# Opening sums of the tree scan computed a block ahead, the normalisation spread over steps, and 128 extra columns in odd steps

### Which function is being tuned?

```python
d = jnp.sum(adj, axis=-1)
dinv = jnp.where(d != 0, 1.0 / jnp.where(d != 0, d, 1.0), 0.0)
norm_adjT = jnp.swapaxes(adj, 1, 2) * dinv[:, :, None]
def step(h, i):
    x = jnp.take(h_e, i, axis=1)
    row = jnp.take(norm_adjT, i, axis=1)
    x_par = jnp.einsum('bj,bjd->bd', row, h)
    iou = x @ W_ioux.T + b_ioux + x_par @ W_iouh.T + b_iouh
    r, z = jnp.split(iou, 2, axis=1)
    r, z = (jax.nn.sigmoid(r), jax.nn.sigmoid(z))
    hc = jnp.tanh(x @ W_coux.T + b_coux + x_par * r @ W_couh.T + b_couh)
    h_new = z * x_par + (1.0 - z) * hc
    h = jax.lax.dynamic_update_slice(h, h_new[:, None, :], (0, i, 0))
    return (h, None)
...
x = _layernorm(x + scan_result, axis=-1)
```

### What does the change do?

The products of a span's opening sums (`tiled`) are moved into the last four steps of the span before, with the rows of its last block left out by the mask; that block's part is added by 16 matmuls (`cross`) against a matrix that ScalarE prepares in earlier steps (`widen`). The products are turned with their accumulation in PSUM (`turn_ahead`), in the gate banks that are free. Adding the kept input goes to GpSimd (`add_kept`, steps 4 and 5 of the next block), the statistics to VectorE in steps 5 to 7, the reciprocal root to GpSimd in step 0 of the block after, the scaling to ScalarE in steps 3 to 5 of that block (`normalise`). Only the last block is normalised after the scan. TensorE gets a dummy matmul of 128 columns between the z gate and the candidate in odd steps that have no other work there. The diff is cut: renamed banks, semaphores and the DMA queue's new order are left out.

```diff
+        def side(span, p):
+            return (span + p) % 2
+        def gate_column(banks, span, n):
             p, s = divmod(n, S)
-            return ps[:, banks[p % 2], s * B:(s + 1) * B]
+            return ps[:, banks[side(span, p)], s * B:(s + 1) * B]
+        def opening(span):
+            free = 1 - side(span, 0)
+            return R[free], Z[free], C, CORR
...
+            def widen(span, b):
+                q, at = divmod(b, FOUR)
+                nc.scalar.activation(cross_mat(span, q)[:, :, at], crossing[:, span - 1], ACT.Copy,
+                                     scale=same_graph[:, b, 0:1]).then_inc(cross_ready, 1)
+            def normalise(block, g):
+                part = result[:, block % BLOCKS, g]
+                at = block % BLOCKS
+                act.wait_ge(shift_ready, block + 1)
+                nc.scalar.activation(part, part, ACT.Identity, bias=shift[:, at, g:g + 1],
+                                     scale=rstd[:, at, g:g + 1]).then_inc(normed, 1)
+            def take_tiled(span, g):
+                act.wait_ge(base_done, span * NG + g + 1)
+                if g == NG - 1:
+                    act.wait_ge(turned_ahead, span)
+                nc.scalar.copy(base_rows[:, 0], ps[:, (TURN, CORR)[g % 2], :]).then_inc(rows_even, 1)
+            widened = {1: {s: (s,) if s < 4 else (8 + s,) for s in range(S)}, 2: {0: (4, 5), 1: (6, 7)}, 3: {0: (8, 9), 1: (10, 11)}}
+            normalised = {3: (0, 1), 4: (2,), 5: (3,)}
...
+                    if ahead_of:
+                        for b in widened.get(p, {}).get(s, ()):
+                            widen(span + 1, b)
+                    if block > 1:
+                        for g in normalised.get(s, ()):
+                            normalise(block - 2, g)
+                    if ahead_of and n > SPAN - NG:
+                        take_tiled(span + 1, n - SPAN + NG - 1)
+                if ahead_of:
+                    take_tiled(span + 1, NG - 1)
+                    lay_rows(span * BLOCKS + BLOCKS - 1, BLOCKS - 1)
+            for g in range(NG):
+                normalise(LAST - 1, g)
...
+            def add_kept(block, half):
+                groups, at = slice(2 * half, 2 * half + 2), block % BLOCKS
+                alone(pool, consts["identity_in"])
+                pool.wait_ge(kept_in, 16 * (block + 1))
+                alone(pool, consts["identity_in"])
+                pool.wait_ge(h_nm_ready, 2 * block + half + 1)
+                nc.gpsimd.tensor_tensor(result[:, at, groups], result[:, at, groups], h_nm[:, at, groups],
+                                        ALU.add).then_inc(added, 1)
+            def reciprocal_root(block):
+                at = block % BLOCKS
+                alone(pool, consts["identity_in"])
+                pool.wait_ge(moments_ready, block + 1)
+                nc.gpsimd.tensor_tensor(mv[:, at, :, 1], mv[:, at, :, 1], consts["eps"][:, 0:NG],
+                                        ALU.add).then_inc(var_eps, 1)
+                pool.wait_ge(var_eps, block + 1)
+                nc.gpsimd.tensor_tensor(rstd[:, at], mv[:, at, :, 1], consts["minus_half"][:, 0:NG],
+                                        ALU.pow).then_inc(rstd_ready, 1)
...
+                    if s == 0 and block > 1:
+                        reciprocal_root(block - 2)
+                    if s in (4, 5) and block:
+                        add_kept(block - 1, s - 4)
+                    if span + 1 < P // SPAN:
+                        for part in cuts.get(n, ()):
+                            alone(pool, consts["identity_in"])
+                            pool.wait_ge(crossing_in, 16 * 2 * (P // SPAN - 1))
+                            cut_edges(nc, adj_span, adj, keep, span + 1, part, span_cut)
...
+            def measure(block, groups):
+                at = block % BLOCKS
+                dve.wait_ge(added, 2 * block + groups[-1] // 2 + 1)
+                for g in groups:
+                    one = nc.vector.bn_stats(stats[:, at, g, :], result[:, at, g, :])
+                one.then_inc(stats_ready, 1)
+            def gather(block):
+                at = block % BLOCKS
+                dve.wait_ge(stats_ready, 2 * (block + 1))
+                for g in range(NG):
+                    one = nc.vector.bn_aggr(mv[:, at, g, :], stats[:, at, g, :])
+                one.then_inc(moments_ready, 1)
+            def shifts(block):
+                at = block % BLOCKS
+                dve.wait_ge(rstd_ready, block + 1)
+                nc.vector.scalar_tensor_tensor(out=shift[:, at], in0=mv[:, at, :, 0], scalar=-1.0, in1=rstd[:, at],
+                                               op0=ALU.mult, op1=ALU.mult).then_inc(shift_ready, 1)
+            def norm_step(block, s):
+                if s == 2 and block > 1:
+                    shifts(block - 2)
+                if s == 5 and block:
+                    measure(block - 1, (0, 1))
+                if s == 6 and block:
+                    measure(block - 1, (2, 3))
+                if s == 7 and block:
+                    gather(block - 1)
...
+                    if span:
+                        dve.wait_ge(opened, (span - 1) * NG + g + 1)
+                        nc.vector.tensor_tensor(sums[:, :, graphs], ps[:, opening(span)[g], :].rearrange("p (b i) -> p i b", i=SPAN),
+                                                inverse_fm[:, :, graphs], ALU.mult).then_inc(sums_ready if g == NG - 1 else base_read, 1)
+                        continue
...
+                        norm_step(span * BLOCKS + p, s)
...
-                for p in range(BLOCKS):
-                    block = span * BLOCKS + p
-                    dve.wait_ge(h_nm_ready, 2 * (block + 1))
-                    dve.wait_ge(kept_in, (span + 1) * BLOCKS * 16)
-                    nc.vector.tensor_tensor(result[:, p], result[:, p], h_nm[:, p], ALU.add).then_inc(added, 1)
-                    dve.wait_ge(added, block + 2)
-                    for g in range(NG):
-                        one = nc.vector.bn_stats(stats[:, p, g, :], result[:, p, g, :])
-                    one.then_inc(stats_ready, 1)
-                dve.wait_ge(stats_ready, (span + 1) * BLOCKS)
-                nc.vector.memset(spare[:], 0.0)
-                for p in range(BLOCKS):
-                    for g in range(NG):
-                        one = nc.vector.bn_aggr(mv[:, p, g, :], stats[:, p, g, :])
-                    one.then_inc(moments_ready, 1)
-                for p in range(BLOCKS):
-                    dve.wait_ge(rstd_ready, span * BLOCKS + p + 1)
-                    for g in range(NG):
-                        one = nc.vector.tensor_scalar(result[:, p, g, :], result[:, p, g, :], mv[:, p, g, 0:1],
-                                                      rstd[:, p, g:g + 1], ALU.subtract, ALU.mult)
-                one.then_inc(normed, 1)
+            at = LAST % BLOCKS
+            dve.wait_ge(kept_in, 16 * (LAST + 1))
+            dve.wait_ge(h_turned, LAST + 3)
+            nc.vector.tensor_tensor(result[:, at].rearrange("p g d -> p (g d)"), result[:, at].rearrange("p g d -> p (g d)"),
+                                    ps[:, TURN, :], ALU.add).then_inc(added_last, 1)
+            dve.wait_ge(added_last, 1)
+            for g in range(NG):
+                one = nc.vector.bn_stats(stats[:, at, g, :], result[:, at, g, :])
+            one.then_inc(stats_ready, 2)
+            gather(LAST)
+            shifts(LAST - 1)
+            dve.wait_ge(rstd_ready, LAST + 1)
+            for g in range(NG):
+                one = nc.vector.tensor_scalar(result[:, at, g, :], result[:, at, g, :], mv[:, at, g, 0:1],
+                                              rstd[:, at, g:g + 1], ALU.subtract, ALU.mult)
+            one.then_inc(normed_last, 1)
...
+            def tiled(span, g, bank):
+                for k in range(NG):
+                    for c in range(FOUR):
+                        b = g * GB + k * FOUR + c
+                        one = nc.tensor.matmul(ps[c * SPAN:(c + 1) * SPAN, bank, k * P:(k + 1) * P],
+                                               adj_span[:, b, :], X[:, b, :], start=True, stop=True)
+                one.then_inc(base_done, 1)
...
+            def turn_ahead(span, g):
+                pe.wait_ge(rows_even, 2 + (span - 1) * NG + g + 1)
+                if g == NG - 2:
+                    pe.wait_ge(hc_ready, span * SPAN)
+                for k in range(NG):
+                    one = nc.tensor.matmul(ps[:, opening(span)[g], k * P:(k + 1) * P], base_rows[:, 0, k * P:(k + 1) * P], identity[:],
+                                           start=k == 0, stop=False, skip_group_check=True)
+                if g == NG - 2:
+                    one.then_inc(turned_ahead, 1)
+            def cross(span, q):
+                pe.wait_ge(cross_ready, span * FOUR * FOUR)
+                for g in range(NG):
+                    one = nc.tensor.matmul(
```

(142 more changed lines are left out.)

95 lines of the change are left out of this document (34 added, 61 removed).

### What does the profiler show before the change?

One profiled execution on the slowest core, in us unless ns is written; L12 is line 12 of the kernel. 1 busy time (PEld: TensorE's weight loads), 2 busy tenths in 40 slices (PEclk: granted clock), 3 DMA queues, 4 the chain that ended last, 5 costly groups with the idle time before them and its releaser, 6 DMA issues. The chain is left out here.

```text
span 1159.6 us, 24642 instructions
## 1 busy us (share of the span) xinstructions
PE 998.6 (86%) x8413; PEld 656.4 (57%) x8413; DVE 856.1 (74%) x2855; ACT 505.2 (44%) x1254; POOL 546.6 (47%) x809
## 2 busy tenths in 40 slices
PE   8999999999999999995949972589868878986883
PEld 4565656565565656563737862456545645654551
DVE  3667777777777787776456999577887887788886
ACT  3444444444444444443316767533424423342441
POOL 2233534333343534343016655655736745573662
PEclk9999999999999999997988995586999988699997
DMA  5012110202011110100003005405443352544331
GB/s 166 3 40 61 39 41 17 74 10 74 20 56 32 38 44 15 57 15 10 14 29 54 2 14 189 186 3 125 119 143 106 76 141 75 120 116 142 70 79 48
DMA packets 74543, 77.22 MB, mean 67 GB/s; under 512 B 30705, under 2 KB 52529, under 8 KB 73905
## 3 DMA queue, kind: packets, MB, share of 16 engines
q1 hardware_dynamic: 73553, 75.14, 24.3%
q10 hardware_dynamic: 864, 0.49, 0.1%
HBM read 60.03 MB, written 11.38 MB: 62 GB/s over the span
## 5 line engine op out<-in xcount | busy, mean ns | idle before, releaser
L456 POOL TENSOR_TENSOR zh<-z,h 128x512 f32<-128x512 f32 x64 | 96.7, 1510 | 218.4 <-ACT z L391 218.4
L595 DVE TENSOR_TENSOR n<-n,z 128x512 f32<-128x512 f32 x80 | 71.6, 895 | 51.5 <-ACT n L401 51.2
L585 DVE SCALAR_TENSOR_TENSOR n_pre<-ps,b_hh,r 128x512 f32<-128x512 f32 x80 | 59.6, 745 | 65.4 <-ACT r L389 65.4
L389 ACT ACTIVATE r<-ps,b_rz 128x512 f32<-128x512 f32 x80 | 55.0, 687 | 118.5 <-PE ps L731 118.4
L1750 POOL TENSOR_TENSOR hn<-hn,far 128x256 f32<-128x256 f32 (+7 forms) x116 | 87.9, 758 | 13.0 <-DVE hn L1840 13.0
L391 ACT ACTIVATE z<-ps,b_rz 128x512 f32<-128x512 f32 x80 | 55.0, 687 | 82.3 <-PE ps L735 82.3
L1695 ACT ACTIVATE ps<-ps,bias 128x64 f32<-128x64 f32 x128 | 37.2, 290 | 106.4 <-PE ps L1896 106.4
L686 PEld LDWEIGHTS ps<-h,w_hh 128*128 128x128 f32 x256 | 48.6, 190 | 61.2 <-issue 61.2
L731 PE MATMUL ps<-agg_sb,w_both 128*128 128x512 f32 x160 | 83.0, 600 | 0.0
L733 PE MATMUL ps<-agg_sb,w_both 128*128 128x512 f32 x160 | 81.7, 592 | 0.0
L735 PE MATMUL ps<-agg_sb,w_both 128*128 128x512 f32 x160 | 81.7, 592 | 0.0
(11 more groups left out here) (228 smaller groups left out, 2525.1 us busy)
## 6 DMA issues: line engine op xcount, KB each, us to landing
coefs<-near_coefs SPq DMA_DIRECT2D x16, 320.0 KB, 6.8
coefs<-near_coefs SPq DMA_DIRECT2D x16, 288.0 KB, 7.0
h_in<-in_x_fm SPq DMA_DIRECT2D x16, 256.0 KB, 3.9
x_rows<-in_x_nm SPq DMA_DIRECT2D x16, 256.0 KB, 4.1
adj<-in_adj_nm SPq DMA_DIRECT2D x16, 256.0 KB, 3.0
X<-in_x_nm SPq DMA_DIRECT2D x8, 512.0 KB, 4.0
inverse_fm<-inverse_by_node SPq DMA_DIRECT2D x4, 1024.0 KB, 9.2
coefs<-near_coefs SPq DMA_DIRECT2D x16, 256.0 KB, 6.9
```

Of the source, the lines that this page charges most:

```text
L456: nc.gpsimd.tensor_tensor(zh[:, s, :], z[:, s, :], src[:, s, :], ALU.mult).then_inc(zh_ready, 1)
L585: nc.vector.scalar_tensor_tensor(out=n_pre[:, s, :], in0=ps[:, HN[s], :], scalar=b_hh[:, 2:3], in1=r[:, s, :], op0=ALU.add, op1=ALU.mult). ...
L595: nc.vector.tensor_tensor(n[:, s, :], n[:, s, :], z1[:, s, :], ALU.mult).then_inc(n_scaled, 1)
```

### How fast was the old version?

| what | value |
|---|---|
| time, median of 3 runs (lowest to highest) | 1158.76 us (1157.07 to 1159.28) |
| the profiled execution's own time | 1161.37 us |
| its span in the trace | 1159.6 us |
| its mean granted TensorE clock | 0.923 |
| busy share of the span: PE, DVE, POOL, ACT | 86%, 74%, 47%, 44% |

### What did the forecast say?

The prediction took the scan as a chain of 128 steps with three boundaries between spans and a tail. From 1159 us, less 36 (boundaries), 10 (tail) and 6 (clock), plus 16 (VectorE) and 10 (GpSimd), it forecast 1133 us, range 1115 to 1150.

### What happened to the run time?

The edit saved 1.1% of the run time.

The changed kernel takes 1146.05 us, median of 4 runs (1142.45 to 1147.91), against 1158.74 us for the kernel before on the same chip (4 runs): a ratio of 0.9893, with a 95% interval of 0.9868 to 0.9917. It is faster, by about 12.7 us, half of the 26 us that were forecast. What follows accounts for these 16.1 us.

A forecast was written before the change was run, and what follows sets the result against it.

The forecast's parts named there:

- The boundaries: Three pauses between spans, 18.3 us each from last candidate to next first gate: about 6.3 us each after, 36 us saved.
- The tail: After the last span, 19.9 us before: one block's normalisation of four stays, estimated at 10 us, another 10 us saved.
- VectorE's pieces in the steps: Statistics 0.87 us, aggregation and shifts about half a microsecond a block: 1.1 us a block lengthening, 16 us over 15 blocks.
- GpSimd's pieces: Addition and root in the steps, some 2.7 us a block: about a quarter delays a step, 10 us added.
- ScalarE's pieces: ScalarE's added work inside the steps: fits gaps, as do the 128 dummy columns, with no time added.
- The clock: Granted clock, 0.84 in the third span and 1.00 in the fourth: shorter pauses and denser work bring back about 6 us.
- The way to slower that was named: VectorE's and GpSimd's added 4 us a block wholly on the chain, 60 us against 46 saved: 1173 us; slower: chance 0.09.

### Why was the prediction right in direction and twice too large?

The main cause: taking the opening sums and the normalisation out of the three boundaries and the tail saved 37 us where 46 were forecast (60.1 to 32.5 us and 18.9 to 9.3 us in the profiled executions), and the steps of the scan gave 22.7 us of it back (320.2 to 342.9 us) where 20 net of the clock were forecast. Leaving the normalisation out of the steps shortened them by 15.6 us and the kernel by about 17 us, so two thirds of what was given back goes with the normalisation: about 11 us as longer steps at full clock, the rest as more time at half clock.

- **The boundaries, forecast at 36 us saved: the step that failed.** The prediction sized what stays of a boundary at 6.3 us: 3 up to the first sum operation, 2.8 for the four, 0.5 to the gate. Measured at the first boundary: 5.0, 3.3 and 1.2 us, and 27.6 us saved in all. The 3 us counted no turns of the opening sums on TensorE behind the last candidate; with those two sets left out a boundary shrank by 1.17 us. The four operations came 0.9 us apart, paced by the cross matmuls of TensorE and not by their own 0.7 us. The gate stood behind 16 matmuls of the gates of x on TensorE.
- **The tail, forecast at 10 us saved**: 9.6 us measured. One block's normalisation stays, of four.
- **VectorE's pieces in the steps, forecast at 16 us.** With them left out the steps shrank by 10.5 us, about half of it by less half clock. The prediction took the operation after the tanh as always behind them. It put aggregation and shifts together at about half a microsecond a block; with the shift alone left out, the steps in which it stands were 5.3 us shorter in sum.
- **GpSimd's pieces, forecast at 10 us.** GpSimd and ScalarE together account for the remaining 5 us of the 15.6.
- **Put at nothing: ScalarE's pieces, said to fit gaps.** The widening of the cross matrix stood ahead of the next node's sigmoid. It lengthened the steps from nodes 8, 16 and 24 of the first three spans by 0.09, 0.38 and 0.57 us, 3.1 us in all, and not those of the fourth span, which has none.
- **Not counted at all: TensorE's work for the next span in a span's last steps.** With the normalisation out, the last two steps of the first three spans were still 5.1 us longer in sum than before, and the last span was back at its old length. Leaving all turns of the opening sums out of the changed kernel, of which one set of 1.16 us stands between z gate and candidate in each of these steps, made the last two steps 1.0 us a span shorter; the rest was not taken apart.
- **The clock, forecast at 6 us given back: the second step that failed.** Time at half clock inside the steps went up, from 58 to 78 us. The steps that touched half clock (24 before, 30 after) were longer than the mean of the same step at full clock by about 12 us in sum before and 14 to 16 us after, depending on which executions give the full-clock mean. So the clock took 2 to 4 us more in place of giving 6 back, and about 20 of the 22.7 us are there at full clock; the 77 of the 124 steps that ran at full clock in both kernels grew by 13.9 us. Taking the 128 dummy columns out again left time (ratio 0.9908 against 0.9893, intervals overlapping) and half-clock time (77 us) as they were, so as far as these runs show the dummies did fit gaps.

The sum in the terms of the forecast: 8.4 us missing at the boundaries, 0.4 at the tail and 2.7 us more in the steps (22.7 against 26 less 6), against 1.5 us gained at the start. That takes the forecast of -26 to the -16.1 of the profiled executions, to a tenth; the medians lie 12.7 us apart. Inside the steps two misses nearly cancel: less growth at full clock than the 26 us forecast, and the 6 us of clock that did not come. The way to slower that was named, all added work on the chain, did not come: about 4 us a block were added on VectorE and GpSimd, and about 1 us a block, clock included, lengthened the scan.

What stays open is why the half-clock stretches come where they do. Single executions of the variants had between 34.5 and 78 us of them, and the least were those without the shift, without VectorE's part or without any of the normalisation. Busy time of the changed kernel before and in one such stretch:

```profile
868.00:879.00 11.00, 9.37 (x168) 6.66 (x160) 9.61 (x44) 5.63 (x22) 8.37 (x17) 1.00 0.16 28
879.00:886.00 7.00, 6.87 (x86) 5.08 (x86) 5.80 (x23) 3.43 (x12) 5.01 (x9) 0.51 1.01 260
```

TensorE was busy 85% of the time at full clock, and the clock fell all the same. The DMA engines were much busier in this half-clock stretch (a share of 1.01 against 0.16), but in another one, from 1104.3 to 1114.5 us, their share was 0.10, so their traffic alone does not explain it. The Trainium skill ("TensorE: Matmul & The Clock Gate", Part 1) describes activity as what releases the lower clock; the dummies, which add activity, changed nothing that these runs can show, so no run here shows what would hold the clock up in these steps.

### What carries over to other kernels?

Work moved out of a pause into a chain of dependent steps is not free: price it by which engine's next operation stands behind it in each step, and look at every small operation on its own. What stays of a shortened pause is a chain over several engines, so list it link by link from the order of each engine's instructions, with the preparatory work that now queues in front of it. Extra activity for the clock should be tested alone, as it may do nothing. When leaving work out also changes the granted clock, compare the steps that ran at full clock in both executions before the whole difference is put down to the work.

### What did the runs show of the hardware?

An operation of VectorE on 128x4 elements took 0.81 us in the median of 15, and 0.99 us at the most, although it takes 0.13 us when GpSimd does nothing at its time. One line of the changed kernel: minimum, median and maximum of its durations in ns; then its instance in the tail:

```profile
L1907 DVE SCALAR_TENSOR_TENSOR shift<-mv,rstd x15: 129/806/990, 806.6 to 1138.0; 128x4 f32<-128x4 f32 x15
```

```profile
1137.98 0.13 DVE L1907 SCALAR_TENSOR_TENSOR shift<-mv,rstd 128x4 f32<-128x4 f32 x1
```

In all 14 steps it started 0.16 or 0.35 us behind an addition of GpSimd and ended 0.02 us behind the end of it, whether that made 0.58, 0.80 or 0.99 us. Both its tensor inputs lie in SBUF; the operation just before it, with one input in PSUM, took its usual 0.23 us beside the same addition. The Trainium skill ("SBUF — State Buffer", Who interferes with whom) states that a VectorE instruction with two SBUF inputs contends with a GpSimd instruction that reads SBUF, and that the later one blocks until the first is done; by that rule, the traces agree in both cases. No run moved one of its inputs to PSUM or the addition to another time, so the contention itself is argued and not tested.

The turns that accumulate into PSUM as ordinary matmuls show 8 matmul records and 1.16 us for four 128x128 tiles, where the plain turn of a block shows 4 records and 0.75 us; the prediction had no term for them.
